# Moving the small products of a causal attention stage between the two units of a batch

**Profiler page.** How to read it: one execution, slowest core, us unless ns; L and a number is a source line. 1 busy time by engine, 2 the same in 40 slices (tenths; PEclk the granted TensorE clock), 3 DMA queues, 4 the chain that set the end, 5 groups by cost and what they waited for, 6 DMA issues and landing times. The chain is left out here.

```text
span 2559.0 us, 42696 instructions
## 1 busy us (share of the span) xinstructions
PE 2332.1 (91%) x14763; PEld 1289.3 (50%) x14763; DVE 1833.1 (72%) x5284; ACT 1463.9 (57%) x3272; POOL 639.6 (25%) x559
## 2 busy tenths in 40 slices
PE   5899999999989999999995999999999988999994
PEld 2444444444444444445432566666666654555552
DVE  3878778877878878787854667676767863577676
ACT  2366666656766666666672466666664223565552
POOL 4101211202212112121122122222221135355513
PEclk8899999999999999999997999999999997999997
DMA  7543553526444353434214000000000003333323
GB/s 131 104 76 53 104 85 72 87 48 109 77 71 86 58 109 68 67 78 67 44 35 124 17 9 17 9 17 9 11 15 9 1 12 107 85 85 88 93 55 91
DMA packets 138565, 159.17 MB, mean 62 GB/s; under 512 B 23218, under 2 KB 108637, under 8 KB 138256
## 3 DMA queue, kind: packets, MB, share of 16 engines
q1 hardware_dynamic: 128560, 140.09, 27.5%
q0 software_dynamic: 9216, 14.78, 3.1%
q10 hardware_dynamic: 576, 1.57, 0.2%
HBM read 105.18 MB, written 61.74 MB: 65 GB/s over the span
## 5 line engine op out<-in xcount | busy, mean ns | idle before, releaser
L570 ACT ACTIVATE pf<-psT 128x512 f32<-128x512 f32 (+3 forms) x1536 | 671.5, 496 | 378.5 <-PE psT L896 285.6
L663 DVE CUSTOM_DVE_ANT_0 psS<-psS,mask_qk 128x128 f32<-128x128 f32 (+3 forms) x1024 | 495.1, 499 | 202.8 <-PE psS L884 200.1
L884 PE MATMUL psS<-ks,qs 96*128 96x512 bf16 (+3 forms) x1536 | 507.5, 335 | 36.7 <-DVE m L663 20.6
L893 PE MATMUL psT<-qs,ks 99*128 99x512 bf16 (+3 forms) x1536 | 492.1, 329 | 12.6 <-ACT pf L570 11.1
L666 DVE TENSOR_REDUCE m<-psS 128x1 f32<-128x512 f32 x512 | 350.4, 684 | 43.6 <-PE psS L884 40.6
L865 PE MATMUL psO<-pf,vx 128*32 128x512 f32 (+3 forms) x3072 | 293.3, 500 | 0.0
L884 PEld LDWEIGHTS psS<-ks,qs 96*128 96x128 bf16 x1536 | 151.0, 98 | 272.2 <-issue 95.7
L1433 POOL TENSOR_TENSOR l_pn<-l_pr,l_rs 128x1024 f32<-128x1024 f32 x64 | 121.4, 1897 | 547.7 <-DVE l_rs L1662 547.7
L896 PE MATMUL psT<-mask_kq,ident_b 128*128 128x128 bf16 x1024 | 223.5, 220 | 0.0
L893 PEld LDWEIGHTS psT<-qs,ks 99*128 99x128 bf16 x1536 | 150.7, 98 | 121.2 <-ACT pf L570 74.1
L1400 POOL DMA_INDIRECT chosen_scratch<-h_xb,rowT x128 | 128.6, 1005 | 120.9 <-DVE h_xb L1838 75.2
(11 more groups left out here) (281 smaller groups left out, 4060.8 us busy)
## 6 DMA issues: line engine op xcount, KB each, us to landing
qs<-part_scratch SPq DMA_DIRECT2D x192, 128.0 KB, 6.2
ks<-part_scratch SPq DMA_DIRECT2D x192, 128.0 KB, 6.8
part_scratch<-qp SPq DMA_DIRECT2D x32, 384.0 KB, 2.6
part_scratch<-kp SPq DMA_DIRECT2D x32, 384.0 KB, 3.4
xin<-in_L_attn_x_dram SPq DMA_DIRECT2D x8, 1024.0 KB, 13.0
xres<-in_L_attn_x_dram SPq DMA_DIRECT2D x8, 1024.0 KB, 15.6
x_scratch<-xn SPq DMA_DIRECT2D x32, 256.0 KB, 2.1
l_xu<-x_scratch SPq DMA_DIRECT2D x16, 512.0 KB, 3.9
```

The source lines that it names most:

```text
L570: act.activation(pf[:, m % RING, h, 0:w], psT[:, n % 3, 0:w], ACT.Exp, scale=SCALE).then_inc(ex, 1)
L663: v.tensor_tensor_reduce(out=psS[:, ns % 3, 0:w], in0=psS[:, ns % 3, 0:w], in1=mask_qk[:, 512 - w:512], scale=1.0, scalar=-3e38, op0=ALU.a ...
L884: pe.matmul(psS[:, ns % 3, 0:w], qs[g1][0:QK_ROWS, i, P * j:P * j + P], ks[g1][0:QK_ROWS, i, a:a + w], start=True, stop=True).then_inc(sc, 1)
L893: last = pe.matmul(psT[:, n % 3, 0:w], ks[hg][:, i, P * j:P * j + P], qs[hg][:, i, a:a + w], start=True, stop=not diag)
```

**Old kernel.**

| what | value |
|---|---|
| median of three runs | 2561.33 us |
| the profiled execution: time, span | 2560.69 us, 2559.0 us |
| PE busy | 2332.1 us (91%) |
| DVE busy | 1833.1 us (72%) |
| ACT busy | 1463.9 us (57%) |
| POOL busy | 639.6 us (25%) |
| mean granted TensorE clock | 0.970 |

**Computes.**

```python
xn = (x - mu) / jnp.sqrt(var + 1e-06) * ln_g + ln_b
qkv = xn @ w_qkv.T + b_qkv                     # q, k, v: 16 heads of 16
scores = jnp.einsum('bhqd,bhkd->bhqk', q, k) * scale
scores = jnp.where(causal[None, None], scores, -jnp.inf)
probs = jax.nn.softmax(scores / 0.1, axis=-1)
gate = jnp.clip(jax.nn.sigmoid(xn @ w_ent.T + b_ent), 0.1, 2.0)[:, None, None, :, 0]
out = jnp.einsum('bhqk,bhkd->bhqd', probs * gate, v)
out = out.transpose(0, 2, 1, 3).reshape(b, s, h)
attn = (out @ w_out.T + b_out) * 0.1
x = _layernorm(x + attn)
...
x = _layernorm(x + ffn(x))
```

**Modification.** The slot table is new. `SHIFT` goes from 32 to 28. The projections of the first unit of a batch move from beats 23 to 39 to beats 65 to 87; the output projection moves from 66 to 81 to 37 to 56; of the four `at` transposes two are done in the second unit of their own batch. The parts of the first unit are stored at beats 78 and 95, and its two halves of `stacks` are both issued at the end of the step. The split of the maxima starts four beats earlier for `m0` and three for `m1`. Two GpSimd operations, the addition of the bias to `xres` and the last `pj` subtraction in the second unit, now wait until a split is done. In the first step, before any score, the load of the second input follows the stacks.

```diff
--- before.py
+++ after.py
@@ -211,20 +211,20 @@
         CHUNK_ENDS = (3, NCH - 1)
         ITEMS = NQD * NCH
 
-        SHIFT = 32
-        M1_SLOT = 37
-        XT_SLOT = (9, 12, 15, 18)
-        PJ_SLOT = {0: (23, 28, 33, 39), 1: (9, 15, 20, 26)}
-        AT_SLOT = (48, 51, 55, 58)
-        Y_SLOT = (66, 71, 76, 81)
-        V_SLOT = (40, 44, 49, 55, 65, 71, 76, 81)
-        GATE_SLOT, VX0_SLOT, VX1_SLOT = 58, 66, 10
-        OT_SLOT = {0: {45: 3, 61: 0, 89: 1, 92: 2}, 1: {32: 3, 58: 0, 61: 1, 84: 2}}
-        M0_SLOT = {0: 87, 1: 87}
-        M0_CHAIN, M1_CHAIN = BEATS // 2 + 1 + SHIFT, SHIFT
+        SHIFT = 28
+        M1_SLOT = 33
+        XT_SLOT = (6, 15, 19, 23)
+        PJ_SLOT = {0: (65, 70, 79, 87), 1: (6, 15, 20, 25)}
+        AT_SLOT = {0: {2: 2, 27: 3}, 1: {2: 0, 88: 1}}
+        Y_SLOT = (37, 46, 51, 56)
+        V_SLOT = (29, 37, 41, 46, 55, 64, 69, 78)
+        GATE_SLOT, VX0_SLOT, VX1_SLOT = 49, 53, 10
+        OT_SLOT = {0: {10: 3, 42: 0, 61: 1, 75: 2}, 1: {11: 3, 51: 0, 60: 1, 74: 2}}
+        M0_SLOT = {0: 83, 1: 83}
+        M0_CHAIN, M1_CHAIN = BEATS // 2 + 1 + SHIFT, SHIFT + 1
         CHAIN = {0: (0, 1), 1: (2, 3), 2: (4,)}
-        PARTS_OUT = {0: (35, 45), 1: (22, 33)}
-        STAT_SLOT, NORM_SLOT = 62, 78
+        PARTS_OUT = {0: (78, 95), 1: (23, 36)}
+        STAT_SLOT, NORM_SLOT = 57, 78
         TWO_PART = ("v", "pj", "y")
 
         def flags(b, hg, mid):
@@ -241,7 +241,7 @@
 
             u = 2 * b + hg
             if kind == "at":
-                return at_out, 4 * (b - 1) + k + 1
+                return at_out, at_no(b, hg, k)
             if kind == "v":
                 return v_sum, 8 * (b + 1) + k + 1
             if kind == "xt":
@@ -256,6 +256,10 @@
                 return o_out, chunk_no(u, k) + 1
             return y_sum, 4 * (b - 1) + k + 1
 
+        def at_no(b, hg, k):
+
+            return 4 * (b if hg else b - 1) + k + 1
+
         def chunk_no(u, k):
 
             return 4 * u + k if k < 3 else 4 * (u - 1) + 3
@@ -268,8 +272,9 @@
                 out[M1_SLOT] = ("m1", 0)
             out.update({s: ("ot", k) for s, k in OT_SLOT[hg].items() if f["tail" if k == 3 else "main"]})
             if f["epi"]:
-                out.update({s: ("at", k) for k, s in enumerate(AT_SLOT)})
                 out.update({s: ("y", k) for k, s in enumerate(Y_SLOT)})
+            if f["main"] if hg else f["epi"]:
+                out.update({s: ("at", k) for s, k in AT_SLOT[hg].items()})
             if f["vals"]:
                 out.update({s: ("v", k) for k, s in enumerate(V_SLOT)})
             if f["ahead"]:
@@ -378,7 +383,7 @@
                     sp.dma_start(qs[g][QK_ROWS:QK_ROWS + PARTS, 4 * half:4 * half + 4, :],
                                  stat_dram[half].rearrange("(c h t) k -> c h (t k)", c=PARTS, h=4)).then_inc(m_in, 16)
 
-                if hg == 0 and (mid or 0 <= b + 2 < B):
+                if hg == 0 and (mid or 0 <= b < B - 2):
 
                     need(sp, xn_ready, NT * (b + 2))
                     sp.dma_start(xin[:], x[b + 2].rearrange("(t p) n -> p t n", p=P)).then_inc(x_in, 16)
@@ -390,7 +395,7 @@
                         maxima(u, 1)
                     if f["proj"] and n in PARTS_OUT[hg]:
                         parts_out(PARTS_OUT[hg].index(n))
-                    if f["proj"] and n == BEATS // 2:
+                    if f["proj"] and hg == 1 and n == BEATS // 2:
                         stacks(0)
                     if f["ahead"] and n == M0_SLOT[hg] + 1:
                         maxima(u + 1, 0)
@@ -400,9 +405,13 @@
                         sp.dma_start(x1_dram[b - 1][2 * P * k:2 * P * k + 2 * P, :].rearrange("(t p) n -> p t n", p=P),
                                      xn[:, 2 * k:2 * k + 2, :]).then_inc(x1_out, 16)
                 if f["proj"]:
-                    if not mid and (b, hg) == (-1, 0):
-                        need(sp, stk[0][0], 192)
+                    if hg == 0:
+                        stacks(0)
                     stacks(1)
+                if (b, hg) == (-1, 0):
+                    sp.wait_ge(stk[0][0], 192)
+                    need(sp, xn_ready, NT)
+                    sp.dma_start(xin[:], x[1].rearrange("(t p) n -> p t n", p=P)).then_inc(x_in, 16)
 
             every_step(sp, step)
             sp.wait_ge(x1_out, 16 * 4 * B)
@@ -439,7 +448,7 @@
                 f = flags(b, hg, mid)
                 u = 2 * b + hg
                 for n in range(BEATS):
-                    if not mid and (b, hg, n) == (-1, 0, 46):
+                    if not mid and (b, hg, n) == (-1, 0, 94):
                         need(pool, pj_lo, 4)
                         for g in range(2):
                             need(pool, k_ones, g)
@@ -449,6 +458,8 @@
 
                         need(pool, xr_in, 16 * b)
                         need(pool, bo_ok, 1)
+                        if f["main"]:
+                            need(pool, m_chain, 5 * (2 * u + 2))
                         pool.tensor_tensor(xres[:], xres[:], bo[:].unsqueeze(1).to_broadcast([P, NT, H]), ALU.add)\
                             .then_inc(xr_ok, 1)
                     if f["norm"] and n == STAT_SLOT + 13:
@@ -476,6 +487,8 @@
                         cols = slice(512 * half, 512 * half + 512)
                         need(pool, pj_mid, e + 1)
                         need(pool, pj_rest, e + 1)
+                        if f["main"] and hg == 1 and k == 3:
+                            need(pool, m_chain, 5 * (2 * u + 2))
                         pool.tensor_tensor(dst[:, 2, cols], rest[:, k % 2, :], dst[:, 1, cols], ALU.subtract).then_inc(pj_lo, 1)
                     if f["epi"] and n - 6 in Y_SLOT:
                         k = Y_SLOT.index(n - 6)
@@ -545,10 +558,10 @@
                         need(act, pj_rest, 4 * (u + 2) + k + 1)
                         act.activation((kp if isk else qp)[:, 1, 512 * half:512 * half + 512], rest[:, k % 2, :],
                                        ACT.Copy).then_inc(pj_mid, 1)
-                    if f["epi"] and n - 1 in AT_SLOT:
-                        k = AT_SLOT.index(n - 1)
+                    if (f["main"] if hg else f["epi"]) and n - 1 in AT_SLOT[hg]:
+                        k = AT_SLOT[hg][n - 1]
                         kt, half = divmod(k, 2)
-                        need(act, at_ps, 4 * (b - 1) + k + 1)
+                        need(act, at_ps, at_no(b, hg, k))
                         act.activation(AOT[:, kt, 512 * half:512 * half + 512], bank_of("at", b, hg, k), ACT.Copy).then_inc(at_out, 1)
                     if f["epi"] and n - 11 in Y_SLOT:
 
@@ -811,8 +824,8 @@
                         src, done = (AO, at_ps) if kind == "at" else (xn, xt_ready)
                         if kind == "xt":
                             need(pe, xn_ready, NT * (b + 1) + 4 * half + 4)
-                        elif k == 0:
-                            need(pe, o_out, 4 * u)
+                        else:
+                            need(pe, o_out, 4 * (2 * b if hg else 2 * b - 1) + 3 + half)
                         for t in range(4):
                             last = pe.transpose(to[:, P * t:P * t + P], src[:, 4 * half + t, P * kt:P * kt + P], ident[:])
                     elif kind == "ot":
```

**Predicted.** The prediction took in-order TensorE to pace the causal stage, with only its idle time, about 90 us over eight batches, to be won. Gains of 3 to 5, 18 and 1 or 2 us made some 20 us: 2541 us, range 2522 to 2560.

**Outcome.** The kernel needs nearly the same time, 0.32% more.

The changed kernel took 2569.6 us (median of 20 runs, 2566.83 to 2576.1) against 2561.99 us for the kernel before (20 runs, 2554.76 to 2571.76): ratio 1.0032, interval 1.0023 to 1.004. It is slower by about 8 us. The profiled execution has a span of 2567.6 us.

A forecast was written before the change was run, and what follows sets the result against it.

The forecast's parts named there:

- if a fifth of the idle 90 us goes, that is 18 us: Causal stage: TensorE idles 11.3 us per batch, about 90 us over eight batches; thinning VectorE's clusters wins 18 us.
- my sum: Causal stage: collisions 3 to 5 us, clusters 18 us, ends of the stage 1 or 2 us, some 20 us together.
- the two bad stretches: Second unit of a batch: neighbouring 10 us stretches where TensorE idles 1.6 and 1.9 us, said to await score banks.
- The three gains named: Causal stage: fewer GpSimd collisions 3 to 5 us, thinner VectorE clusters 18 us, ends of the stage 1 or 2 us.
- GpSimd kept clear of the split: Split of the maxima: GpSimd's long operations held behind it avoid few collisions, worth perhaps 3 to 5 us in all.
- The strongest way to the other side: First unit's end: stacks land after beat 28 or delay the maxima's load; TensorE waits 2 or 3 us per batch, about 2578 us.
- My 15 us for the first half of them and 25 for all: First unit's end: 24 stack loads at 0.7 of the DMA engines take 15 us for half, some 25 us for all.

**Why the prediction was wrong.**

I forecast 2541 us, about 20 us less, because the change spreads the small products and a fifth of TensorE's idle time should go. It came out at 2569.6 against 2561.99 us, 1.0032 of the time before, and outside my range of 2522 to 2560. Slower by 0.3% was in the class "within 0.5%", which had a chance of 0.22.

**The main cause.** The change moved the output projections of the first unit from beats 66 to 81 to beats 37 to 56. The ScalarE dot products that follow each by 11 beats came to beats 48, 57, 62 and 67. They need a product of GpSimd that takes 2.5 us, and at beats 57 and 62 ScalarE stands 1.1 and 2.0 us until it is there. ScalarE works in order, so the exponentials behind the dots come late and TensorE waits for their banks: 27.4 us over six batches, where it was 7.6 us before. With those dots alone moved two beats further back in the changed kernel it took 2549.85 us, 19 us less than the changed kernel and 10 us less than the kernel before (ratio 0.9958, interval 0.9944 to 0.9973). It is the place that costs and not the wait as such: in the kernel before ScalarE waited even longer for these products, 32.9 us over six batches against 21.3, and delaying three of the four groups of dots by two beats there won nothing (ratio 1.0049, interval 1.0021 to 1.0076). Why the new place costs more is argued and not shown: I take it to be the full-width exponentials that follow there from beat 64 on; in the old place the blocks behind the last two groups of dots grow narrower. But the first group there, at beat 77, stands for 1.9 us with full-width blocks behind it and TensorE does not wait, so the width alone does not explain it.

**The step that failed** is "if a fifth of the idle 90 us goes, that is 18 us". It took idle time of TensorE for time that can be won, and put the cost of the new places at nothing. Both were wrong. First, idle time did go: all waits of TensorE fell from 67.8 to 59.6 us over six batches, those for the shared bank `psM` from 42.3 to 12.8. But in the second units, which I had singled out, a fall of the idle time from 5.5 to 3.2 us bought nothing: at full clock they took 79.2 us before and after, with two transposes more in them. Second, I followed each moved product to TensorE and VectorE and not to the operations that hang on it: the normalization, GpSimd's product, ScalarE's dots. The first units became 84.1 to 85.8 us long, where they had been 81.3 to 84.3.

**What the second units did gain was the clock, for which my sum had no term.** In the profiled execution of the kernel before, four of the six second units in the middle had 3.4 us at half clock, and one of these also waited 1.3 us for the load of the maxima; in the changed kernel none did. That made 7.9 us over six batches against 12.6 us lost in the first units. It is also nearly all that the kernel with the later dots has over the kernel before: 7.9 of 8.9 us over the same batches. Whether the new slots are what keeps the clock up is open. With the dots delayed in the kernel before, the second units kept their old slots and met no half clock either, while five of six first units did; and there is one trace of each kernel.

**My reading of the two bad stretches was wrong as well.** I put their idle time down to the banks of the scores, given back late by the maximum or the exponential. In the trace of the kernel before, 1.6 us of their 3.5 us were a wait for the shared bank until VectorE had read the values (`vst`), 1.3 us the load of the maxima, which TensorE waited for only this once in six batches, and 0.5 us score banks.

**Small errors of the sum.** The three gains named (3 to 5, 18, 1 to 2 us) add up to 22 to 25 us and not to 20. And two units are 162.3 us, not 150, which leaves the idle time nearly as it was (10.8 us).

**GpSimd kept clear of the split: the mechanism right, the size wrong.** I gave it 3 to 5 us in all, since the median subtraction was untouched at 185 ns. With the two waits taken out of the changed kernel it took 2602.57 us, 33 us more than with them. The median hides this: in six first units GpSimd's 4.50 us addition meets the split, one subtraction then takes 2.5 to 4.2 us, and the transpose of the maxima waits up to 3.98 us for it, 18.0 us in all. Part of the rest of the 33 us lies in the granted clock, which was 0.50 for 6.6 us behind one such stall of 3.98 us; the unit with it is 7.0 us longer than without. The change itself, by starting the split at beat 29 instead of 32 with `m1` due at 33 instead of 37, made the meeting dear; its waits take that away again. In the kernel before, the addition or the subtractions behind it stretched the split in every first unit from 271 us on too, by up to 2.9 us, and the transpose of the maxima waited for none of them. In the changed kernel the longest first subtraction is 191 ns against 2856 ns before:

```profile
L636 DVE TENSOR_TENSOR mr<-mn,mp x32: 182/185/191, 84.3 to 1322.6; 128x32 f32<-128x32 f32 x32
```

So this part is no gain over the kernel before that could be booked in full, but a condition for the rest. What it would be worth in the old table was not run.

**The strongest way to the other side was the wrong one.** I named the transfers: 24 loads at the end of the first unit, landing after beat 28. They do land later (the loads of `qs` take a median of 7.7 us instead of 6.2), but TensorE waits for none of them. My 15 us for the first half of them and 25 for all were short: in one batch they had landed 18.0 and 28.4 us after the first was issued, the first half 3.0 us ahead of beat 28. The 2578 us that I gave for that case would have been a loss of 17 us; the loss was 8 us, and by another cause.

**What is open.** The dots explain the sign: without their wait the kernel with the new slots is 10 us faster than the kernel before, though mostly by the clock. Of the 8.6 us between the two profiled executions only some 4.9 lie between the first unit and the last; 1.3 us come before the first unit and 2.8 us from the last unit to the first product of the feed-forward part (98.6 and 101.4 us, at granted clocks of 0.88 and 0.83), and 0.4 us are won back behind it. Whether these belong to the change was not tested. Nor was it found out why a second unit takes 79.2 us whatever its idle time.

**What to carry to other kernels.**

When a piece of work is moved in a table of slots, move its whole tail in your mind: list the operations on every engine that follow it at a fixed distance, and read for each how long its input takes and what stands behind it in that engine's order. A distance in beats is not a distance in time: the same eleven beats took 9.5 to 12.9 us in one unit of the kernel before and 10.1 to 13.3 us in the changed one. And what an engine waits for is not what a change can win. Sum its waits by what is waited for, all rows of them, and then set the lengths of the same unit side by side, those with a fall of the clock apart: here the waits fell by 8 us and the time rose by 5.

**What the runs showed of the hardware.**

A 128x32 subtraction on VectorE that begins just after a long GpSimd operation on SBUF ends with it: 4.22 us beside 4.50 us, against 0.19 us alone. Behind TensorE's stall of 3.98 us the granted clock was 0.50 for 6.6 us (0.70 over the next 10 us), so a stall cost more than its own length: the first unit with it was 91.2 us long instead of 84.2. A second unit with 3.4 us at half clock took 80.8 us; at full clock the second units came out at 79.2 us in both slot tables, with TensorE idle for 5.5 us in one and 3.2 us in the other.
